# A shorter warm-up, a bank for each half of the first norm, gate and up weights in four parts, and new orders of work on four engines

### Which function is being tuned?

```python
def qlinear(x, wq, scale):
    return x @ ((wq.astype(float32) - 128.0) * scale[:, None]).T

def ffn(x):                         # 256 -> 704 -> 256
    return qlinear(silu(qlinear(x, wq_gate, s_gate)) * qlinear(x, wq_up, s_up), wq_down, s_down)

def attn(x):                        # 32 heads, keys of 4, values of 8
    delta = shifted_by_one_token(x) - x
    z = tanh((x + delta * mu_x) @ Wx1).reshape(1, 1024, 5, 32)
    mr, mw, mk, mv, mg = einsum('blnr,nrd->blnd', z, Wx2)      # one for each n
    r, k, v, g = (x + delta * m) @ W    # for each of the four
    w = tanh((x + delta * mw) @ Ww1) @ Ww2 + bw
    decay = exp(-exp(w))
    # over the tokens: o = r (S + bonus k v);  S = S * decay + k v
    o = groupnorm(o) * gn_w + gn_b
    return (o * silu(g)) @ Wo

x = x + 0.5 * ffn(layernorm(x))
x = x + attn(layernorm(x))
x = x + 0.5 * ffn(layernorm(x))
```

### What was edited?

- The warm-up has two products of 512 columns and one of 256 where it had three and one. Each product is two matmul instructions in the trace.
- The second half transpose writes a bank of its own and no longer runs a product on zeros behind it.
- The gate and up weights are loaded in four parts; the third (block 3) is requested before the x of the second quarter, the fourth behind it. ScalarE converts parts 0, 2 and 3.
- ScalarE runs one Silu on a constant first, which loads that function's table, and converts part 0 between the two half normalisations. VectorE sets its pads and carry after the first half has been split, and converts part 1 after the second.
- The lists of TensorE, VectorE, ScalarE and GpSimd have the same steps in another order from there on (ScalarE's `load_silu` moved from its later place to the front, and `weights(3)` is new).

```diff
--- before.py
+++ after.py
@@ -47,7 +47,7 @@
 RLO, GLO, MIX = 32, 64, 5
 QUADRANTS = P // RLO
 ZROWS = QUADRANTS * RLO
-WARM_UP = 3
+WARM_UP = 2
 EPS = 1e-5
 ZERO_POINT = 128.0
 OWN_SIGNAL = ("o", "down")
@@ -67,7 +67,7 @@
 
 POOL_READS = tuple((h, q) for h in range(NQ) for q in range(PAIRS))
 
-WGU_PARTS = ((0, 256), (256, 768), (768, WGU))
+WGU_PARTS = ((0, 256), (256, 768), (768, 1024), (1024, WGU))
 
 WD_PARTS = ((0, 2), (2, FULL))
 
@@ -319,13 +319,14 @@
 
             def half_transpose(s):
                 pe.wait_ge(xn_ready if s else half_xn, 1)
-                b = take_next(6, ("half_xT", s))
+                b = take_next(6 + s, ("half_xT", s))
                 if s == 0:
                     pe.wait_ge(idt_in, 16)
                 for c in range(KC):
                     ins = pe.transpose(b[:, c * P:(c + 1) * P], xn[:, 0, s, c * P:(c + 1) * P], idt[:, :])
                 done(ins, ("half_xT", s))
-                keep_busy(1, TQ)
+                if s == 0:
+                    keep_busy(1, TQ)
 
             def transpose_x(l):
 
@@ -521,29 +522,29 @@
 
 
             warm_up(); half_transpose(0); half_transpose(1); gate_up(0, 0); gate_up(0, 1); gate_up(0, 2)
-            gate_up(0, 3); transpose_x(1); gate_up(0, 4); gate_up(0, 5); gate_up(1, 0); gate_up(1, 1); gate_up(1, 2)
-            gate_up(1, 3); down(0, 0); transpose_x(2); gate_up(1, 4); down(0, 1); down(0, 2); down(0, 3); down(0, 4)
-            down(0, 5); gate_up(1, 5); gate_up(2, 0); gate_up(2, 1); gate_up(2, 2); transpose_x(3); gate_up(2, 3)
-            down(1, 0); down(1, 1); down(1, 2); down(1, 3); down(1, 4); down(1, 5); gate_up(2, 4); gate_up(2, 5)
-            transpose_x(4); gate_up(3, 0); gate_up(3, 1); down(2, 0); down(2, 1); gate_up(3, 2); gate_up(3, 3)
-            down(2, 2); down(2, 3); transpose_x(5); low_rank(0); down(2, 4); down(2, 5); mix_rates(0); gate_up(3, 4)
...
+            gate_up(0, 3); gate_up(0, 4); transpose_x(1); gate_up(0, 5); down(0, 0); down(0, 1); gate_up(1, 0)
+            gate_up(1, 1); gate_up(1, 2); down(0, 2); transpose_x(2); gate_up(1, 3); gate_up(1, 4); gate_up(1, 5)
+            down(0, 3); down(0, 4); down(0, 5); gate_up(2, 0); gate_up(2, 1); gate_up(2, 2); transpose_x(3)
+            down(1, 0); gate_up(2, 3); down(1, 1); down(1, 2); down(1, 3); down(1, 4); down(1, 5); transpose_x(4)
+            gate_up(2, 4); gate_up(2, 5); gate_up(3, 0); down(2, 0); gate_up(3, 1); low_rank(0); down(2, 1)
+            gate_up(3, 2); down(2, 2); mix_rates(0); down(2, 3); down(2, 4); gate_up(3, 3); down(2, 5)
...
 
 
         @block.vector
@@ -810,34 +811,34 @@
                 b = full(dve, ("attn", h))
                 dve.tensor_tensor(rows_of(h), halves(b[:, :]), rows_of(h), ALU.add).then_inc(attn_added, 1)
 
-            pads(); carry(0); half_stats(0); half_stats(1); half_split(0); middle_weights(); half_split(1)
-            norm_stats(1); hidden(0, 0); down_weights(0); norm_stats(2); hidden(0, 1); split_x(1); hidden(0, 2)
-            hidden(0, 3); hidden(0, 4); norm_stats(3); hidden(0, 5); down_weights(1); low_last(0); hidden(1, 0)
-            hidden(1, 1); hidden(1, 2); split_x(2); scale_down(0); hidden(1, 3); hidden(1, 4); hidden(1, 5)
-            hidden(2, 0); norm_stats(4); low_last(1); split_x(3); hidden(2, 1); hidden(2, 2); scale_down(1)
-            hidden(2, 3); hidden(2, 4); hidden(2, 5); norm_stats(5); hidden(3, 0); hidden(3, 1); low_last(2)
...
+            half_stats(0); half_stats(1); half_split(0); pads(); carry(0); half_split(1); middle_weights()
+            norm_stats(1); hidden(0, 0); hidden(0, 1); down_weights(0); norm_stats(2); split_x(1); hidden(0, 2)
+            hidden(0, 3); hidden(0, 4); down_weights(1); hidden(0, 5); norm_stats(3); low_last(0); hidden(1, 0)
+            hidden(1, 1); hidden(1, 2); split_x(2); hidden(1, 3); hidden(1, 4); scale_down(0); hidden(1, 5)
+            low_last(1); norm_stats(4); hidden(2, 0); hidden(2, 1); split_x(3); hidden(2, 2); scale_down(1)
+            hidden(2, 3); shift(0); hidden(2, 4); hidden(2, 5); hidden(3, 0); norm_stats(5); low_last(2)
...
 
 
         @block.scalar
@@ -1000,28 +1001,28 @@
                     act.activation(ogn[:, c, :], oc[:, c, :], ACT.Identity, scale=col(C_GNW + c),
                                    bias=col(C_GNB + c)).then_inc(ogn_ready, 1)
 
-            half_normalise(0); half_normalise(1); half_high_x(0); half_high_x(1); weights(0); gate(0, 0); weights(2)
-            normalise(1); gate(0, 1); gate(0, 2); high_x(1); high_h(0, 0); high_h(0, 1); gate(0, 3)
-            last_down_weights(); gate(0, 4); high_h(0, 2); high_h(0, 3); normalise(2); gate(0, 5); gate(1, 0)
-            high_h(0, 4); high_h(0, 5); gate(1, 1); gate(1, 2); high_x(2); gate(1, 3); high_h(1, 0); normalise(3)
-            high_h(1, 1); high_h(1, 2); high_h(1, 3); gate(1, 4); gate(1, 5); gate(2, 0); high_h(1, 4); high_h(1, 5)
-            high_x(3); high_h(2, 0); gate(2, 1); gate(2, 2); high_h(2, 1); high_h(2, 2); normalise(4); gate(2, 3)
...
+            load_silu(); half_normalise(0); weights(0); half_normalise(1); half_high_x(0); half_high_x(1)
+            gate(0, 0); weights(2); gate(0, 1); weights(3); high_h(0, 0); normalise(1); high_h(0, 1); gate(0, 2)
+            high_x(1); gate(0, 3); gate(0, 4); high_h(0, 2); gate(0, 5); gate(1, 0); high_h(0, 3); normalise(2)
+            high_h(0, 4); high_h(0, 5); last_down_weights(); gate(1, 1); gate(1, 2); high_x(2); high_h(1, 0)
+            high_h(1, 1); gate(1, 3); gate(1, 4); high_h(1, 2); gate(1, 5); high_h(1, 3); normalise(3); high_h(1, 4)
+            high_h(1, 5); gate(2, 0); high_x(3); gate(2, 1); gate(2, 2); gate(2, 3); normalise(4); high_h(2, 0)
...
 
 
         @block.gpsimd
@@ -1085,20 +1086,20 @@
                                    rt[:, h % 2, :].unsqueeze(1).to_broadcast([P, 2, TQ]),
                                    state[:, h % 2, 2 * q:2 * q + 2, 0:TQ], ALU.mult).then_inc(read_ready, 1)
 
-            constants(); half_root(0); half_root(1); root(1); root(2); low_h(0, 0); low_h(0, 1); low_h(0, 2)
-            low_h(0, 3); low_h(0, 4); root(3); halve_sdown(); low_h(1, 0); low_h(1, 1); low_h(1, 2); low_h(1, 3)
-            add_ffn(0); low_h(1, 4); low_h(2, 0); root(4); low_h(2, 1); low_h(2, 2); add_ffn(1); low_h(2, 3)
-            low_h(2, 4); root(5); low_h(3, 0); low_h(3, 1); low_h(3, 2); add_x(0, "w"); add_x(0, "v"); add_x(0, "k")
-            add_ffn(2); root(6); add_x(0, "r"); low_h(3, 3); low_h(3, 4); add_x(0, "g"); add_x(1, "w")
-            add_x(1, "v"); add_x(1, "k"); add_x(1, "r"); read_state(0, 0); read_state(0, 1); read_state(0, 2)
...
+            constants(); half_root(0); half_root(1); root(1); low_h(0, 0); low_h(0, 1); root(2); halve_sdown()
+            low_h(0, 2); low_h(0, 3); low_h(0, 4); root(3); low_h(1, 0); low_h(1, 1); low_h(1, 2); add_ffn(0)
+            low_h(1, 3); low_h(1, 4); root(4); low_h(2, 0); low_h(2, 1); low_h(2, 2); low_h(2, 3); add_ffn(1)
+            low_h(2, 4); root(5); low_h(3, 0); low_h(3, 1); add_x(0, "w"); add_x(0, "v"); add_x(0, "k"); add_ffn(2)
+            add_x(0, "r"); low_h(3, 2); low_h(3, 3); low_h(3, 4); add_x(0, "g"); root(6); add_x(1, "w")
+            add_x(1, "v"); add_x(1, "k"); read_state(0, 0); read_state(0, 1); read_state(0, 2); read_state(0, 3)
...
 
 
         @block.sync
@@ -1126,8 +1127,9 @@
             load(idt[:, :], ident, idt_in)
             load_wgu(1)
             load(tab[:, :], table, tab_in)
+            load_wgu(2)
             load_x(1)
-            load_wgu(2)
+            load_wgu(3)
             load_wd(0)
             load_x(2)
             load_wd(1)
```

### What does the profiler show before the change?

How to read it: one execution, slowest core, us unless ns; L and a number is a source line. 1 busy time by engine, 2 the same in 40 slices (tenths; PEclk the granted TensorE clock), 3 DMA queues, 4 the chain that set the end, 5 groups by cost and what they waited for, 6 DMA issues and landing times.

```text
span 151.1 us, 3087 instructions
## 1 busy us (share of the span) xinstructions
PE 143.9 (95%) x1012; PEld 118.1 (78%) x1012; DVE 123.0 (81%) x274; ACT 99.7 (66%) x207; POOL 91.6 (61%) x115
## 2 busy tenths in 40 slices
PE   6969999999999999999999999999999999999990
PEld 3449999999878577756785868976699699999980
DVE  3166894969986979999999999999999976684763
ACT  3369997797817754216695348995669199966750
POOL 2304768696647877928866679677435634275940
PEclk9999999999999999999999999999999999999999
DMA  4999900000000000000000000000000000002222
GB/s 120 268 361 301 290 13 2 2 0 4 2 0 0 4 0 0 0 4 0 2 0 0 4 0 0 2 4 0 0 0 0 2 4 0 0 0 74 71 70 69
DMA packets 6751, 6.33 MB, mean 42 GB/s; under 512 B 912, under 2 KB 6224, under 8 KB 6736
## 3 DMA queue, kind: packets, MB, share of 16 engines
q1 hardware_dynamic: 6736, 6.14, 13.6%
HBM read 5.09 MB, written 1.05 MB: 41 GB/s over the span
## 4 chain that ended last, share of the span: by engine, by line
PE 80%; DVE 12%; issue 3%; ACT 2%; POOL 0%; DVEq 0%; POOLq 0%
PE bank L360 23%; PE bank L392 12%; PE bank L464 12%; PE bank L313 4%; DVE state L778 4%; PE bank L518 4%; PE bank L336 3%; PE bank L499 3%; PE bank L413 3%; PE bank L474 3%; PE bank L403 3%; PE bank L494 2%; PE bank L382 2%; PE bank L451 2%; PE bank L406 1%
## 5 line engine op out<-in xcount | busy, mean ns | idle before, releaser
L1064 POOL TENSOR_TENSOR hlo<-hf,hhi 128x256 fp32r<-128x256 f32 x38 | 29.1, 781 | 17.2 <-ACT hhi L923 16.9
L360 PE MATMUL bank<-xhi,wgu_r 128*128 128x256 f32 x176 | 37.3, 293 | 0.8 <-ACT wgu_r L868 0.6
L360 PE MATMUL bank<-xlo,wgu_r 128*128 128x256 f32 x176 | 35.3, 282 | 0.0
L360 PEld LDWEIGHTS bank<-xhi,wgu_r 128*128 128x128 f32 x176 | 27.4, 189 | 3.1 <-DVE wd_int L745 1.2
L652 DVE SCALAR_TENSOR_TENSOR hf<-bank,tab,silu 128x256 f32<-128x256 f32 (+1 forms) x48 | 22.1, 480 | 8.3 <-ACT silu L913 6.3
L360 PEld LDWEIGHTS bank<-xlo,wgu_r 128*128 128x128 f32 x176 | 27.1, 188 | 0.0
L1077 POOL TENSOR_TENSOR mix<-mix,xlt 128x512 f32<-128x512 f32 x20 | 21.9, 1113 | 7.8 <-DVE mix L731 4.7
L913 ACT ACTIVATE silu<-bank,tab 128x256 f32<-128x256 f32 (+1 forms) x48 | 21.3, 468 | 7.0 <-PE bank L360 6.6
L1084 POOL TENSOR_TENSOR vrep<-rt,state 128x512 f32<-128x512 f32 x16 | 19.3, 1217 | 8.6 <-DVE state L778 8.4
L923 ACT ACTIVATE hhi<-hf 128x256 fp32r<-128x256 f32 (+1 forms) x48 | 18.8, 412 | 8.1 <-DVE hf L652 6.8
L778 DVE TENSOR_TENSOR_SCAN state<-bank,state,vrep 128x256 f32<-128x256 f32 x32 | 21.7, 731 | 0.0
(11 more groups left out here) (102 smaller groups left out, 250.4 us busy)
## 6 DMA issues: line engine op xcount, KB each, us to landing
xs<-x SPq DMA_DIRECT2D x3, 256.0 KB, 6.6
out<-xs SPq DMA_DIRECT2D x3, 256.0 KB, 2.1
wgu_int<-wgu SPq DMA_DIRECT2D x1, 640.0 KB, 6.3
wgu_int<-wgu SPq DMA_DIRECT2D x1, 512.0 KB, 4.7
wd_int<-wd SPq DMA_DIRECT2D x1, 384.0 KB, 7.7
xs<-x SPq DMA_DIRECT2D x2, 128.0 KB, 2.1
wgu_int<-wgu SPq DMA_DIRECT2D x1, 256.0 KB, 3.0
wd_int<-wd SPq DMA_DIRECT2D x1, 256.0 KB, 6.6
```

The costliest lines, as they stand in the source:

```text
L360: ins = pe.matmul(to, wgu_r[:, c, w:w + P], part[:, at:at + 2, c, :] if wide else part[:, at, c, :], start=(n == 0 and c == 0), stop=(n == ...
L1064: pool.tensor_tensor(hlo[:, j, 0:w], hf[:, n % RING, 0:w], hhi[:, j, 0:w].bitcast(fp32), ALU.subtract).then_inc(hlo_ready, 1)
```

### How long did it take before?

| | |
|---|---|
| median of three executions | 152.11 us (151.97 to 152.48) |
| the profiled execution | 152.96 us, its span in the trace 151.1 us |
| TensorE busy (PE) | 143.9 us, 95% of the span |
| VectorE busy (DVE) | 123.0 us, 81% |
| ScalarE busy (ACT) | 99.7 us, 66% |
| GpSimd busy (POOL) | 91.6 us, 61% |
| gate and up weights, part 0 (256 KB) | requested at 1.63 us, 3.0 us to landing |
| gate and up weights, part 1 (512 KB) | requested at 2.61 us, 4.7 us to landing |
| at the head, ScalarE | conversion of part 0 0.62 us, half normalisation 0.60, copy of a half transpose 0.38, table load 1.28 |
| at the head, VectorE | subtraction of a half 0.42 us, conversion of part 1 0.69, pads and carry 0.5 |
| a product on zeros of 512 columns | 1.71 us, two instructions |
| read from and written to HBM | 5.09 MB and 1.05 MB |

### Did it help?

Faster: a run takes 1.0% less time than it did.

The changed kernel took 150.56 us in the median of four executions (150.40 to 151.06), beside 152.13 us for the kernel before: a ratio of 0.990, 95% interval 0.987 to 0.993. The forecast was 149.9 us, in a range of 148.9 to 151.3. The profiled execution took 151.06 us, with a span of 149.2 us where the one of before had 151.1.

A forecast was written before the change was run, and what follows sets the result against it. It took TensorE, held by warm-up and waits until 10.09 us, then almost unbroken to about 90, ScalarE and VectorE next, and TensorE again from 120, to bound the kernel; 152.1 - 1.9 (head) - 0.3 (orders) = 149.9 us, range 148.9 to 151.3.

The forecast's parts named there:

- The warm-up counted with 1.71 us: At TensorE's head: removing one product takes 1.71 us of warm-up away, so that it ends near 5.75 us.
- The course of the head: Up to the second gate-and-up: ScalarE sets the pace, TensorE starts at about 7.6 us, second block near 9.15, gain 1.9 us.
- The following quarter should not stall: Second quarter, behind the head: no stall, since the silu table, loaded ahead, takes 1.28 us from ScalarE's start of the stream.
- The new orders counted with 0.3 us of their own: From 80 to 120 us: TensorE is idle only 0.6 us, so the new lists have little to win, 0.3 us.
- The condition that the gain passes only if the new order starts the attention earlier: From 80 to 120 us: VectorE nearly full; attention's first low-rank step, now ahead of two more gate-and-up blocks, lets the gain pass.
- The strongest way to the other side: In the middle, VectorE, with 1.2 us to spare, waits 2.8 us more for projections and scans: 152.7 us; slower 0.08.

### Why was the prediction right, and which of its steps were not?

The prediction said 149.9 us, within 148.9 to 151.3; it was 150.56 and, in a second comparison, 150.54, and the direction was right. The forecast gain was 2.2 us, counted from three executions of the kernel before with a median of 152.1. The measured gain was 2.11 us beside eleven executions of it (152.65), and there most of the 0.6 us by which the time came out higher lies in the starting value. Beside four executions (152.13) the gain was 1.57 us, and the miss is in the gain.

The main cause is the one that it named in the first place: TensorE starts its first gate-and-up sooner, and nearly all of that reaches the end. In the two traces the start moved from 10.09 to 7.75 us, and the last addition on VectorE from 148.03 to 146.13 us, 1.9 us earlier; the spans fell as much, from 151.1 to 149.2 us. With one product less in the warm-up and nothing else changed, the start led by 1.30 us and the last addition by 1.29. In a second profile of the changed kernel the start led by 2.48 us and the last addition by 2.49, but these two agree only in sum: TensorE pauses inside the first gate-and-up for the low half, so that the second led by 2.21 us, and the new orders brought 0.28 us back behind it. The changed kernel with three products has the same 0.3 us (1.17 us of lead at the second gate-and-up, 1.48 at the last addition).

The way from 152.6 to 150.5 us, from runs that had only parts of the change: one product less in the warm-up, 151.7 us; all of the new head with the old lists behind it, 151.8; two down steps of the first quarter placed ahead of the second quarter's gate-and-up as well, 151.0; the whole change, 150.5. The last three differences are between executions that scatter by 0.4 to 0.9 us, and they come from two comparisons (152.57 and 152.65 us for the kernel before), so a step of 0.4 us is only roughly known. Within the new head, the bank for each half, the four weight parts, the early table load and the new order of conversions and pads were not taken apart.

- **The warm-up counted with 1.71 us: mis-sized.** Taken away alone, the product was worth 0.87 us in the median; put back into the changed kernel it cost 0.48 us. The 1.71 us came from one trace, in which all products were slow, and that execution (152.96 us) was among the longer ones: of 29 others three were slower. In another execution of the same warm-up the matmuls of 512 columns went from 0.855 us to 0.43 us each already at about 4.6 us, and the transpose behind the warm-up began at 5.9 us instead of 7.3. The ratio of two is that of TensorE's two levels, 1.2 and 2.4 GHz, and the record of the granted clock begins at 4.40 us in that trace and at 7.13 us in the other. The Trainium skill, in "TensorE: Matmul & The Clock Gate", section "What's actually happening", says that the array runs at 1.2 GHz by default, that activity releases it to 2.4 GHz, and that the moment differs between runs; the spacing of the weight loads and the two records agree.
- **The course of the head: right in its order, within 0.5 us in its times.** It put TensorE's first gate-and-up at 7.6 us, and the trace has 7.75. It held that the pads, which VectorE sets between the two subtractions, delay the second one to 8.0 us; it began at 7.66, and VectorE's conversion of the weights for the second gate-and-up was done at 8.67 us and not at 9.1, so that this block came at 8.94 us and not at 9.15. The lead at that point was 2.2 us (11.14 less 8.94), where 1.9 had been forecast.
- **"The following quarter should not stall": missed.** x of the second quarter, requested behind the third weight part, landed at 9.68 us. VectorE waited 1.04 us for it, and TensorE stood 0.47 us for the normalised quarter. (The last weight part was 0.18 us late for ScalarE, where the forecast had it in time.) In a second profile of the same kernel x had landed by 9.06 us, and the way from the first gate-and-up to the last addition was 0.45 us shorter (137.93 us). With x requested ahead of that part it was 137.93 us as well, and the median, 150.40 us, could not be told from the changed kernel's.
- **The new orders counted with 0.3 us of their own, as a matter apart from the head: right in size only, by another way.** With the old head the new lists took 152.91 us against 152.57, so they win nothing alone. With the new head they did bring some 0.3 us from the second gate-and-up on, but not where the forecast looked for it: TensorE's idle time from 80 to 120 us, which they were to lessen, rose. Left out, they cost 1.3 us (151.80 against 150.54), since the old lists threw away what the head won beyond the warm-up: TensorE started at 7.86 instead of 8.79 us, and ended at 146.75 instead of 146.74. About half of these 0.93 us went where TensorE came to the second quarter before ScalarE's copy and VectorE's subtraction had made its parts (waits of 0.31 and 0.16 us at 14.2 us). With two down steps in between, ready by then, these waits vanished, the way from the second gate-and-up to the last addition was 0.72 us shorter, and the time fell from 151.8 to 151.0 us. The condition that the gain passes only if the new order starts the attention earlier was not borne out: with one product less and all lists as they were, the whole 1.3 us passed.
- **The strongest way to the other side, VectorE waiting longer in the middle: did not happen.** From 80 to 120 us VectorE was busy 38.7 us as against 38.8. TensorE does wait more there (1.6 us idle in place of 0.6), and the end still came 1.9 us earlier.

That the forecast gain of 2.2 us met the 2.1 us of the second comparison is partly luck: for the median execution the warm-up was taken too dear (1.71 us against 0.87) and the rest of the change too cheap (0.5 us against 1.2). Why the remaining new order behind the two down steps is worth about 0.4 us with the new head was not isolated.

### What carries over to other kernels?

A lead won at the head passed to the end here (1.30 us at the start, 1.29 at the end, with a shorter warm-up alone), but only as far as the next stage's input kept up (with the new head and the old lists 0.93 us more at the start were worth nothing at the end): look for the first place where the engine would now arrive too early, and put work that is ready there. Size a filler such as a warm-up by when the first real input is ready (here 5.33 us), and take its cost from several executions, since here one trace showed its products at twice the length that another had. A reordering judged on the old head alone (152.9 us against 152.6) would have been thrown away; it had to be run together with what it serves.

### What did the runs show of the hardware?

- The same matmul on zeros took 0.855 us in one stretch and 0.43 us in the next, and the change fell at about 4.6 us in one execution and behind 6.58 us in another, with the same instructions before it. The record of the granted clock begins at 4.40 and at 7.13 us in these two, and between these times in six of the seven other traces (4.38 us in the seventh); ahead of its beginning the profile prints 1.00 although the matmuls run at half rate. Kernels with three products scattered by about 1.5 us (151.57 to 153.21, 151.93 to 153.44, 150.35 to 151.84), those with two by 0.4 to 0.9 us. With two products the transpose behind the warm-up began between 5.37 us and 5.73 us, close to its input (ready at 5.2 to 5.3), whether the record began at 4.38 or at 6.80 us; with three it began between 5.93 and 7.29 us. So the moment of the change matters less with two.
- The same transfer of 256 KB, requested at about 4.06 us in the changed kernel, had landed at 9.68 us in one execution and by 9.06 us in another, which is 0.47 us or nothing on the path.
- TensorE's idle time in the middle of the kernel rose by 1 us while the work from the second gate-and-up on took 0.3 us less (in the second profile of the changed kernel, whose TensorE idled 1.5 us there): the sum of its idle time is not a measure of what an order is worth.
